# A decoder layer with 64 experts: the taken pages kept in one matrix, and the shared expert's product placed later

## What was changed

- The pages that each tile takes are no longer kept in 32 blocks of 64 columns, to be turned by 64 short products behind the loop. Each tile's page numbers are multiplied by one column of the identity and added to a matrix `kept_pages` (128 x 64), and one product with 32 columns of the identity follows the loop.
- TensorE's `shared_down` goes from third place of a step to the end. VectorE's `shared_gate` and `shared_mul` get lag 4 instead of 3, `add_shared` 5 instead of 4, and the three stand first in the step. On ScalarE `lg_evac` goes ahead of `th_g`.
- The joined lists of TensorE and VectorE stop after the step with the last tile's pages; what is left of the shared expert runs behind the tables.
- In the tables, `hits` is made later, the page order is made ahead of the group words, and `tables` is signalled as soon as the order stands. The weights of the first group are copied ahead of the expert loop.

```diff
+        def drain(lags, ways, since, until=None):
+            deep = -(-max(l for l, _ in lags) // ways) * ways
+            for s in range(NT + since, NT + (deep if until is None else until)):
+                for l, f in lags:
+                    if 0 <= s - l < NT:
+                        f((s - l) // ways, (s - l) % ways)
...
-        taken_pages = part([NT, E])
+        taken_now, kept_pages = (sb(n, [P, E]) for n in ("taken_now", "kept_pages"))
...
             def c_project(k, u):
...
-                pe.wait_ge(*ev("xsh_done", t - 3))
+                pe.wait_ge(*ev("xsh_done", t - 4))
...
             def shared_down(k, u):
...
-                pe.wait_ge(*clipped("ln2_sum", t + 2))
+                pe.wait_ge(*clipped("ln2_sum", t + 3))
...
-            tiles(pe, [(0, c_z_gate), (3, two(ranks)), (4, two(shared_down)), (0, two(c_out)), (1, two(c_transpose)),
-                       (2, x2_transpose), (3, two(shared_up(0))), (2, two(router)), (1, two(c_project)),
-                       (3, two(shared_up(1)))], ways=4)
-            pe.wait_ge(*paged("taken", NT - 1))
-            for t in range(NT):
-                q = pe.matmul(ps_taken[:, t, :], taken_pages[:, t, :], ident[:, 0:2], start=True, stop=True)
-            q.then_inc(sem("taken_ready"), 1)
+            joined = [(0, c_z_gate), (3, two(ranks)), (0, two(c_out)), (1, two(c_transpose)), (2, x2_transpose),
+                      (3, two(shared_up(0))), (2, two(router)), (1, two(c_project)), (3, two(shared_up(1))),
+                      (4, two(shared_down))]
+            tiles(pe, joined, 4, until=3)
+            pe.wait_ge(*paged("kept", NT - 1))
+            pe.matmul(ps_taken, kept_pages[:], ident[:, 0:NT], start=True, stop=True).then_inc(sem("taken_ready"), 1)
...
+            drain(joined, 4, 3)
+            pe.wait_ge(*ev("xsh_done", NT - 1))
             pe.wait_ge(sem("tables"), 1)
...
             tiles(act, [(3, two(top6_negative)), (0, two(z_evac)), (3, two(w_exp)), (3, top6_float), (0, two(w_evac)),
-                        (1, two(group_apply)), (2, apply2), (1, two(scale_shift)), (2, two(x2t_evac)), (3, two(th_g)),
-                        (2, two(lg_evac))], ways=4)
+                        (1, two(group_apply)), (2, apply2), (1, two(scale_shift)), (2, two(x2t_evac)), (2, two(lg_evac)),
+                        (3, two(th_g))], ways=4)
...
+            def page_kept(k, u):
+                t = 2 * k + u
+                dve.wait_ge(*paged("taken", t))
+                dve.scalar_tensor_tensor(kept_pages[:], taken_now[:], ident[:, bass.ds(t, 1)], kept_pages[:], ALU.mult, ALU.add)\
+                   .then_inc(sem("page_steps"), 1)
...
-            tiles(dve, [(3, two(page_offsets)), (3, two(page_need)), (3, two(page_start)), (3, two(page_filled)),
-                        (1, pair_shift), (3, two(page_beyond)), (3, two(page_taken)), (3, two(page_base)),
-                        (3, two(page_place)), (3, two(page_moved)), (4, add_shared), (3, two(page_top)),
-                        (0, two(group_sums)), (3, destinations), (0, two(group_mean)), (1, two(gated)),
-                        (0, pair_in("gn", 0, 0)), (3, two(shared_gate)), (2, two(top6)), (1, two(residual2)),
-                        (2, two(top6_only)), (2, two(top6_index)), (1, two(sums2)), (2, two(top6_out)), (1, two(mean2)),
-                        (2, two(top6_mask)), (1, pair_in("ln2", 1, 1)), (3, two(shared_mul))], ways=4)
+            joined = [(4, two(shared_gate)), (5, add_shared), (4, two(shared_mul)), (3, two(page_offsets)),
+                        (3, two(page_need)), (3, two(page_start)), (3, two(page_filled)), (1, pair_shift),
+                        (3, two(page_beyond)), (3, two(page_taken)), (3, two(page_base)), (3, two(page_place)),
+                        (3, two(page_moved)), (3, two(page_kept)), (3, two(page_top)), (0, two(group_sums)), (3, destinations),
+                        (0, two(group_mean)), (1, two(gated)), (0, pair_in("gn", 0, 0)), (2, two(top6)),
+                        (1, two(residual2)), (2, two(top6_only)), (2, two(top6_index)), (1, two(sums2)),
+                        (2, two(top6_out)), (1, two(mean2)), (2, two(top6_mask)), (1, pair_in("ln2", 1, 1))]
+            tiles(dve, joined, 4, until=3)
...
             done(dve.tensor_scalar(of_block[:], ps_exp[0:1, :], float(E - 1), None, ALU.min))
+            done(dve.memset(packed_f[:], 0.0))
+            dve.wait_ge(sem("order_ready"), 1)
+            done(dve.tensor_scalar(order_f[:], ps_order[0:1, :], 1.0 / P, float(SPARE), ALU.mult, ALU.add))
+            by_two = order_f[:].rearrange("p (g f) -> p f g", f=2)
+            done(dve.scalar_tensor_tensor(order[:], by_two[:, 1, :], 256.0, by_two[:, 0, :], ALU.mult, ALU.add))
+            dve.sem_inc(sem("tables"), 1)
...
+            drain(joined, 4, 3)
             done(dve.reciprocal(winv[:], wsum[:]))
             done(dve.tensor_tensor(weights[:], weights[:], winv[:].unsqueeze(2).to_broadcast([P, NT, K]), ALU.mult))
-            dve.sem_inc(sem("tables"), 1)
...
+            copy_weights(0, 0, dve.value_load(packed[0:1, 0:1], min_val=0, max_val=(1 << 12) - 1))
+            quads(dve, [(2, ux_evac), (1, place_mul), (1, place_sum), (1, copy_later), (2, place_int)],
+                  (copy_later, place_mul), packed)
```

More of the change, by code:

```diff
@@ L57 @@
 LN_EPS, GN_EPS = 1e-5, 1e-3
-PAGE = ("need", "start", "filled", "beyond", "taken", "base", "place", "moved", "top")
+PAGE = ("need", "start", "filled", "beyond", "taken", "base", "place", "moved", "kept", "top")
 PER_TILE = {"pt_ready": 2, "pt_evac": 2, "w_copied": 4, "h_ready": 2, "gu_ready": 2, "page_steps": len(PAGE)}
@@ L107, in credit, with tiles @@
                 eng.sem_inc(sem(name), QUAD_CREDIT.get(name, CREDIT) * PER_TILE.get(name, 1))
-        def tiles(eng, lags, ways=2):
+        def drain(lags, ways, since, until=None):
[4 more added lines that the diff above has]
+                        f((s - l) // ways, (s - l) % ways)
+        def tiles(eng, lags, ways=2, until=None):
             deep = -(-max(l for l, _ in lags) // ways) * ways
@@ L121, in tiles @@
                         f(i + (deep + r - l) // ways, (r - l) % ways)
[L122 to L125, removed]
+            drain(lags, ways, 0, until)
         def expert_of(group, v):
@@ L299, in decoder_layer @@
         pages = [sb(f"pages{u}", [P, E]) for u in range(2)]
-        taken_pages = part([NT, E])
+        taken_now, kept_pages = (sb(n, [P, E]) for n in ("taken_now", "kept_pages"))
+        hits, hit_pages = (part([NT, NT])[0:E] for i in range(2))
         top_place = sb("top_place", [P, 8])
@@ L311, in decoder_layer @@
         cum_t = spare[1][0:E, 4 * NT + 2 * ORD + E:4 * NT + 2 * ORD + E + 1]
-        hits, hit_pages = (prob[u][0:E].rearrange("p h n -> p (h n)").rearrange("p (o t) -> p o t", o=NT) for u in range(2))
         bias_flat = bias[:].rearrange("p a n -> p (a n)")
@@ L377, in decoder_layer @@
         ps_x2t, ps_g, ps_u = bank(5), bank(6, SC), bank(7, SC)
-        ps_taken = psum[0:E, 4, 0:2 * NT].rearrange("p (t c) -> p t c", c=2)
-        ps_start, ps_cum, ps_exp = psum[0:E, 5, 0:E], psum[0:E, 6, 0:E + 1], psum[0:E, 7, 0:BW]
+        ps_taken = psum[0:E, 4, 0:NT]
+        ps_start, ps_cum, ps_exp = psum[0:E, 5, 0:E], psum[0:E, 5, E:2 * E + 1], psum[0:E, 4, E:E + BW]
         ps_page, ps_first, ps_order = psum[0:ORD, 1, 0:BW], psum[0:ORD, 2, 0:BW], psum[0:E, 0, 0:BW]
@@ L1234, in _ @@
             dve.memset(fill[:], 0.0)
+            dve.memset(kept_pages[:], 0.0)
             dve.memset(ones_f[:], 1.0)
@@ L1355, in page_taken @@
                 t = 2 * k + u
-                dve.scalar_tensor_tensor(slot(taken_pages, t), after[:], float(P), pages[u][:], ALU.is_gt, ALU.mult)                   .then_inc(sem("page_steps"), 1)
+                dve.scalar_tensor_tensor(taken_now[:], after[:], float(P), pages[u][:], ALU.is_gt, ALU.mult)\
+                   .then_inc(sem("page_steps"), 1)
             def page_base(k, u):
@@ L1369, in page_moved @@
                 dve.wait_ge(*paged("taken", t))
-                dve.tensor_tensor(current[:], current[:], slot(taken_pages, t), ALU.max).then_inc(sem("page_steps"), 1)
+                dve.tensor_tensor(current[:], current[:], taken_now[:], ALU.max).then_inc(sem("page_steps"), 1)
+            def page_kept(k, u):
+                t = 2 * k + u
+                dve.wait_ge(*paged("taken", t))
+                dve.scalar_tensor_tensor(kept_pages[:], taken_now[:], ident[:, bass.ds(t, 1)], kept_pages[:], ALU.mult, ALU.add)\
+                   .then_inc(sem("page_steps"), 1)
             def page_top(k, u):
@@ L1420, in _ @@
             dve.wait_ge(sem("taken_ready"), 1)
-            done(dve.tensor_copy(taken_of, ps_taken[:, :, 0]))
+            done(dve.tensor_copy(taken_of, ps_taken))
             done(dve.tensor_scalar(is_taken, taken_of, 0.0, None, ALU.is_gt))
             done(dve.tensor_tensor_scan(count_of, ones_f[0:E, 0:NT], is_taken, 0.0, ALU.mult, ALU.add))
```

(33 more changed lines are left out.)

## The computation

```python
x = _layernorm(x + _L0_attn_ref(x, ...))
x = _layernorm(x + _L0_xattn_ref(x, ctx, ctx, ...))
# mixture of experts: 64 experts, 6 for each token, 176 hidden values; two shared experts as one of 352
probs = softmax(x @ gate_w.T)
topk_w, topk_idx = top_k(probs, 6)
topk_w = topk_w / sum(topk_w)
routed_out = sum over the 6 of  topk_w * (silu(x @ w1[e].T) @ w2[e].T)
g, u = split(x @ shared_gate_up.T)
shared_out = (silu(g) * u) @ shared_down.T
x = _layernorm(x + routed_out + shared_out)
```

## Baseline

| quantity | before |
|---|---|
| time, median of 3 | 1121.34 us |
| profiled execution, its own time | 1120.78 us |
| its span | 1118.9 us |
| TensorE matmul (PE) busy | 913.9 us, 82% |
| weight load (PEld) busy | 786.9 us, 70% |
| VectorE (DVE) busy | 799.5 us, 71% |
| ScalarE (ACT) busy | 419.8 us, 38% |
| GpSimd (POOL) busy | 552.1 us, 49% |
| shares of the chain that ended last | PE 72%, DVE 9%, issue 6%, ACT 4%, DMA 3% |
| copy of an expert's weights, L1488, x224 | 645 ns mean |

### Its profile

How to read it: one execution, slowest core, us unless ns; L and a number is a source line. 1 busy time by engine, 2 the same in 40 slices (tenths; PEclk the granted TensorE clock), 3 DMA queues, 4 the chain that set the end, 5 groups by cost and what they waited for, 6 DMA issues and landing times.

```text
span 1118.9 us, 32657 instructions
## 1 busy us (share of the span) xinstructions
PE 913.9 (82%) x9108; PEld 786.9 (70%) x9108; DVE 799.5 (71%) x2480; ACT 419.8 (38%) x1061; POOL 552.1 (49%) x747
## 2 busy tenths in 40 slices
PE   6899999998679999999983999999999999960000
PEld 5787788787568888888872888888888888850000
DVE  6777877777467777777765577666667666728995
ACT  3555555555244445444430222223222223321211
POOL 1122222222137777777772356665666656553553
PEclk9999999999999999999995899999999999985555
DMA  9456556655113333333342666777777777629993
GB/s 298 139 168 191 179 160 183 184 166 160 48 52 111 112 112 112 112 109 111 109 155 87 192 210 219 224 225 244 216 218 232 228 235 230 201 69 322 305 294 125
DMA packets 136188, 197.12 MB, mean 176 GB/s; under 512 B 18397, under 2 KB 111062, under 8 KB 136152
## 3 DMA queue, kind: packets, MB, share of 16 engines
q1 hardware_dynamic: 70376, 106.16, 30.6%
q0 software_dynamic: 20032, 51.55, 12.6%
q10 hardware_dynamic: 45744, 38.96, 12.4%
HBM read 105.76 MB, written 95.03 MB: 179 GB/s over the span
## 4 chain that ended last, share of the span: by engine, by line
PE 72%; DVE 9%; issue 6%; ACT 4%; DMA 3%; POOL 2%; DVEq 1%; ACTq 1%; POOLq 0%; SPq 0%
PE psum L786 10%; PE psum L763 8%; PE psum L723 7%; PE psum L544 6%; PE psum L780 5%; PE psum L767 5%; PE psum L796 4%; PE psum L603 3%; PE psum L557 3%; PE psum L533 3%; PE psum L686 3%; PE psum L661 2%; PE psum L568 2%; PE psum L670 2%; PE psum L582 2%
## 5 line engine op out<-in xcount | busy, mean ns | idle before, releaser
L1090 POOL DMA_INDIRECT expert_results<-arena,udest x224 | 228.5, 1020 | 179.3 <-issue 145.9
L1072 POOL DMA_INDIRECT expert_rows<-row,dest x192 | 189.5, 987 | 55.3 <-issue 51.0
L1488 DVE COPY arena<-arena 128x896 f32 x224 | 131.1, 645 | 31.5 <-PE psum L767 27.7
L1046 POOL TENSOR_TENSOR xnb<-xn,c_bout 128x256 f32<-128x256 f32 x32 | 23.3, 728 | 211.9 <-DVE ln_r L1172 202.4
L786 PE MATMUL psum<-arena 128*128 128x128 f32 x896 | 116.6, 284 | 0.0
L786 PEld LDWEIGHTS psum<-arena 128*128 128x128 f32 x896 | 105.8, 194 | 9.8 <-issue 9.8
L985 ACT ACTIVATE arena<-psum 128x512 f32<-128x512 f32 x56 | 33.5, 598 | 209.6 <-PE psum L767 178.5
L763 PE MATMUL psum<-arena 128*128 128x256 f32 x448 | 110.3, 389 | 0.7 <-ACT arena L994 0.7
L1470 DVE COPY arena<-psum 128x512 f32<-128x512 f32 x112 | 72.1, 686 | 44.4 <-PE psum L796 40.1
L723 PE MATMUL psum<-x2t,c_sgu 128*128 128x128 f32 x768 | 96.0, 275 | 0.0
L723 PEld LDWEIGHTS psum<-x2t,c_sgu 128*128 128x128 f32 x768 | 93.1, 192 | 1.6
(11 more groups left out here) (204 smaller groups left out, 1962.8 us busy)
## 6 DMA issues: line engine op xcount, KB each, us to landing
expert_rows<-zeros SPq DMA_DIRECT2D x64, 536.0 KB, 4.8
arena<-expert_rows ACTq DMA_DIRECT2D x224, 134.0 KB
arena<-in_w_experts SPq DMA_DIRECT2D x64, 448.0 KB
arena<-expert_results SPq DMA_DIRECT2D x32, 768.0 KB, 5.5
xn<-in_x SPq DMA_DIRECT2D x32, 128.0 KB, 2.1
cbt<-in_ctx_t SPq DMA_DIRECT2D x32, 128.0 KB, 4.7
cn<-in_ctx SPq DMA_DIRECT2D x32, 128.0 KB, 2.0
xt<-in_x_t ACTq DMA_DIRECT2D x30, 128.0 KB, 4.8
```

What stands on the lines that cost most here:

```text
L1072: pool.indirect_dma_start(listd, bass.IndirectOffsetOnAxis(ap=dest[u][:, j:j + 1], axis=0), row[u][:], None).then_inc(sem(f"scatter{u}"), 16)
L1090: pool.indirect_dma_start(yd, bass.IndirectOffsetOnAxis(ap=udest[u][:, v:v + 1], axis=0), uy[:, 4 * u + v, :], None, bounds_check=T * K - ...
L1488: dve.tensor_copy(uw[:, 4 * u + v, :], ring[:, bass.ds(e & (WS - 1), 1), :].rearrange("p a n -> p (a n)"))\
```

## A guess before measuring

The prediction took the kernel, where the change acts, to be bound by a round trip between engines. Its sum was 1121.3 + 40 (longer pauses) - 11.5 (gain behind the loop) = 1150 us, range 1132 to 1160.

## On the chip

Slower: a run takes 4.4% more time than it did.

The changed kernel takes 1171.7 us (median of 10 runs, 1166.11 to 1178.72) against 1121.19 us before in the same runs: a ratio of 1.044 with a 95% interval of 1.041 to 1.047, that is slower. One of the ten runs before took 1926.76 us, a slow run that the ratio leaves out.

What follows compares the result with a forecast made beforehand.

Steps and rivals of the forecast that it cites:

- What bounds the loop: Joined loop: a round trip between engines bounds it, 2.01 us from the ranks' end to the output product, down product inside.
- The size of the pause: TensorE's pause ahead of the output product grows from 0.62 to about 2.0 us, 40 us lost in 29 steps.
- the clock: Joined loop: no term for it in the prediction, which counted 29 x 1.38 = 40 us lost.
- The gain behind the loop: Between loop and experts: 11 to 12 us gained from transposes, down product, earlier signal and early weights; experts start earlier.
- The forecast of the signal: Behind the loop: near 6.5 us from products saved, and signal some 3 us earlier with the page order first.

## Looking back

### Why the prediction was wrong in its size

The main cause of the 50 us: TensorE's shared down product left the place in which it filled the wait for a round trip through VectorE and ScalarE, and the wait, left bare, also let the granted clock fall now and then. With that product alone put back the kernel took 1131.01 us instead of 1171.7.

- **What bounds the loop: right.** The prediction said that a step is bound by the way from the rank product over the page operations, the shift and ScalarE to the output product, and that the 1.54 us of down product lie inside it. With two thirds of that product left out of the kernel before, the time stayed (ratio 1.0008, interval 0.9982 to 1.0034) and the pauses rose from 24.7 to 47.7 us. The output product takes no value from the ranks: by the kernel it waits until ScalarE has read the tile before it, as both lie in one PSUM tensor (`ps_co`), and the shift that ScalarE needs for this stands behind four page stages in VectorE's list. Whether the way gets shorter with the shift ahead of them, or with a second such tensor, no run here shows.
- **The size of the pause: right.** It said 0.62 us would become 2.0 us, 40 us in 29 steps. The trace shows 1.97 to 2.23 us in the steady steps, and 38.3 us more pause over the 32 tiles. With a product of the same size that nothing reads put into the pause, the steps did not get longer: between the ends of the loop they took 9.7 to 10.0 us but for one of 10.4.
- **What it left out: the clock. This step failed.** The sum took every step at the speed of the kernel before, where the loop ran at a granted clock of 1.00. After the change seven of 31 steps took 11.3 to 11.7 us instead of about 9.9, with products such as one group of 1.50 us at 2.47 and a granted clock of 0.85 in the stretch. With the pause filled by the product that nothing reads, the clock stayed at 1.00 and the kernel took 1158.66 us: 13 us less (17 by the ratios to the kernel before, 16 by the loop in the two traces).
- **The gain behind the loop: mis-sized.** It forecast 11 to 12 us for the single page product, the down product gone ahead of it, the early signal and the early weights. With the old order of the loop and all of that kept, the kernel gained 0.51% (interval 0.21 to 0.81%), 5 to 6 us. The forecast of the signal was right: it came 9.2 us earlier after the last ranks in the changed kernel, against 9.5 forecast. What failed is that the experts start earlier by as much. In the run with the old order, the loads of the experts' rows started only 5.9 us earlier: they also wait for the last scattered rows, and there and in two more of the runs they started 4.1 us after the end of the last scatter instruction. In the kernel before that wait was hidden (scatter ended at 596.31 us, signal at 603.59). In the changed kernel the loads did start 9.2 us earlier, but the first up product of the experts only 5.8: the last down product of the shared expert ran ahead of the rows' transposes. The early copy of weights bought little there: it began at 662.76 us, behind the last shared sum and the weights' scaling, and VectorE took the first transposed rows, done at 663.71, only at 667.32. This part is read from the traces; no run takes the scatter's wait or the late down product away.
- **Sum with the measured terms:** 1121 + 38 of pause + 13 to 17 of clock - 5 to 6 = 1166 to 1171 us; measured were 1171.7.

The Trainium skill, PSUM — Partial Sum Buffer, Engine vs sequencer instructions, states that matmuls start and complete in program order. The trace agrees: the next twelve shared products had what they wait for at 455.84 us (the multiplication that frees their PSUM), ahead of the pause, and began at 459.15, behind the output product at 458.16.

### What to carry to other kernels

Before moving work on an engine that looks 90% busy, look at what stands on either side of it: a product that stands inside the wait for a round trip through other engines can be free there (two thirds of this one left out gained nothing) and costly elsewhere (38 us of pause for 32 products of 1.54 us). The test is cheap: leave most of it out and see whether the step gets shorter. When a signal is moved earlier, list everything else that its receiver waits for, since the next wait caps the gain, and what now stands between the receiver and its work.

### What the runs showed of the hardware

The granted clock fell in a loop that kept TensorE busy for 8.0 of 10 us: in steps of 9.9 us with pauses of 2.0 to 2.2 us, part of each of seven steps ran at the lower level (1.2 GHz), the first and the last two of the 31 steps not counted. With pauses of 1.4 to 1.6 us in steps of 8.5 us (the kernel before without most of the down product) the loop's middle stayed at 1.00, and with the pause cut to 0.6 to 0.9 us by a product that nothing reads in steps of 9.9 us likewise. So adding 49 us of work that nothing reads made the kernel 13 to 17 us faster.

The Trainium skill, TensorE: Matmul & The Clock Gate, A second HAM failure mode: psum-queue depth-cycling, tells of an engine that idles shortly between groups of matmuls and swings between the two clock levels; the trace of the changed kernel agrees, with 1.50 and 2.47 us for the same twelve products.
